# Splitting the context keys in late steps of the attention loop instead of ahead of it

### What is the reference?

```python
x = x + self_attention(layernorm(x))           # B=4, T=512, D=128, 16 heads of 64
x = x + cross_attention(layernorm(x), ctx)     # ctx: 4 x 154 x 128, 16 heads of 8
x = x + ffn(layernorm(x))                      # mixture gates, 128 -> 512 -> 128

# in the cross attention:
K = key @ Wk_w.T + Wk_b
energy = einsum('bhqd,bhkd->bhqk', Qh, Kh) / sqrt(8)
attn = softmax(energy, axis=1)                 # over the heads
```

### What was edited?

The four rounds of the key split leave the place between the weight split and the loop in POOL's queue. Each becomes a call at the end of one step: after `low_parts(n, 1)` for n = 7, 9, 10 and 11. Its operations stay the same. The wait for `w_pool` goes, and each call waits for its own step's `low_parts` and for its own last write. The buffers are those of before.

```diff
-            rows = slice(4 * XD, 8 * XD)
-            for g in range(XG):
+            def split_keys(n, g):
+                rows = slice(4 * XD, 8 * XD)
                 pool.wait_ge(key_raw, 2 * XG)
-                pool.wait_ge(w_pool, 3)
-                if g:
-                    pool.wait_ge(key_parts, 2 * g)
+                pool.wait_ge(lo_pool, 4 * n + 4)
                 pool.tensor_copy(k_stack[:, g, :], k_raw[:, g, :]).then_inc(key_parts, 1)
                 pool.wait_ge(key_parts, 2 * g + 1)
                 pool.tensor_tensor(k_stack[rows, g, :], k_raw[rows, g, :], k_stack[rows, g, :],
                                    ALU.subtract).then_inc(key_parts, 1)
-
-            pool.wait_ge(key_parts, 2 * XG)
+                pool.wait_ge(key_parts, 2 * g + 2)
@@
                 if n == 8:
                     split_values()
+                if n in (7, 9, 10, 11):
+                    split_keys(n, (7, 9, 10, 11).index(n))
```

### What does the profiler show before the change?

The page is one execution under the profiler, slowest core; times in us unless marked ns, Lnnn a source line. Parts: engine busy times, 40 slices in busy tenths (PEclk is TensorE's granted clock), DMA queues, the critical chain, the costliest instruction groups (busy, mean ns, idle before and its releaser), DMA issues.

```text
span 661.1 us, 17240 instructions
## 1 busy us (share of the span) xinstructions
PE 590.2 (89%) x7236; PEld 330.9 (50%) x7236; DVE 447.5 (68%) x701; ACT 371.0 (56%) x570; POOL 369.2 (56%) x295
## 2 busy tenths in 40 slices
PE   4769999999999999999999999878899999736795
PEld 1235655656565666666666654323366667412231
DVE  2647767678787878778787715677888888572532
ACT  2636666566565655565655522347888887426440
POOL 1487787678767676666767770006887667500000
PEclk9979999999999999999999999988999999755588
DMA  8522242242423232332323200000000000000001
GB/s 258 134 57 50 52 96 49 53 94 49 98 57 90 66 82 66 81 83 64 82 65 90 58 2 0 0 2 3 2 2 3 2 2 4 1 0 0 1 22 41
DMA packets 33311, 32.43 MB, mean 49 GB/s; under 512 B 5361, under 2 KB 31186, under 8 KB 33234
## 3 DMA queue, kind: packets, MB, share of 16 engines
q1 hardware_dynamic: 33234, 31.33, 19.1%
HBM read 5.04 MB, written 1.05 MB: 9 GB/s over the span
## 4 chain that ended last, share of the span: by engine, by line
PE 66%; DVE 19%; ACT 6%; issue 5%; POOL 3%; DMA 1%; POOLq 0%; SPq 0%; DVEq 0%; ACTq 0%
PE ps L1064 63%; DVE m_q L812 6%; DVE xsum L892 4%; PE ps L1217 2%; DVE xe L767 2%; DVE parts L767 1%; POOL r L398 1%; POOL k_stack L365 1%; ACT r L642 1%; ACT xe L623 1%; DVE r L1022 1%; DMA biases<-in_bias_qkv 1%; DVE r L854 1%; ACT xlog L632 1%; ACT r L715 1%
## 5 line engine op out<-in xcount | busy, mean ns | idle before, releaser
L398 POOL TENSOR_TENSOR r<-r 128x1024 f16<-128x1024 f32 x128 | 239.7, 1895 | 91.9 <-ACT r L536 91.9
L812 DVE TENSOR_REDUCE m_q<-ps 128x2 f32<-128x1024 f32 x128 | 156.4, 1222 | 68.4 <-PE ps L1064 68.4
L1064 PE MATMUL ps<-r 96*128 96x64 f16 (+3 forms) x1536 | 157.1, 260 | 5.2 <-ACT r L642 2.1
L536 ACT ACTIVATE r<-ps 128x1024 f32<-128x1024 f32 x128 | 126.3, 1011 | 51.4 <-PE ps L1064 51.2
L1064 PE MATMUL ps<-v_hi,r 128*128 128x65 f16 x2048 | 105.0, 194 | 4.5 <-POOL r L398 4.5
L1064 PEld LDWEIGHTS ps<-r 96*128 96x128 f16 (+3 forms) x1536 | 70.4, 100 | 72.2 <-ACT r L642 9.3
L1064 PEld LDWEIGHTS ps<-v_hi,r 128*128 128x128 bf16 (+1 forms) x2048 | 99.0, 98 | 12.2 <-issue 6.8
L1064 PE MATMUL ps<-v_lo,r 128*128 128x64 f16 x1024 | 100.9, 193 | 0.0
L1064 PEld LDWEIGHTS ps<-v_lo,r 128*128 128x128 bf16 x1024 | 94.2, 99 | 0.2
L883 DVE TENSOR_REDUCE xm<-ps 128x64 bf16<-128x1024 f32 x40 | 49.0, 1225 | 21.0 <-PE ps L1064 20.1
L428 POOL TENSOR_TENSOR xlog_lo<-xlog,xlog_hi 128x64 f16<-128x64 f32 x40 | 12.3, 307 | 84.5 <-ACT xlog L632 84.5
(11 more groups left out here) (196 smaller groups left out, 1055.5 us busy)
## 6 DMA issues: line engine op xcount, KB each, us to landing
r<-parts SPq DMA_DIRECT2D x96, 128.0 KB, 2.5
r<-xe SPq DMA_DIRECT2D x96, 128.0 KB, 2.5
xT<-in_x SPq DMA_DIRECT2D x4, 256.0 KB, 5.8
r<-m_row SPq DMA_DIRECT2D x64, 1.0 KB
out_T<-xT SPq DMA_DIRECT2D x4, 256.0 KB
r<-in_wo SPq DMA_DIRECT2D x1, 512.0 KB, 7.7
r<-in_wq SPq DMA_DIRECT2D x1, 384.0 KB, 4.0
r<-in_wk SPq DMA_DIRECT2D x1, 384.0 KB, 4.4
```

The lines of the kernel that those rows point to most:

```text
L398: pool.tensor_tensor(prob_lo[:, h, tiles, :], prob[:, h, tiles, :], prob_hi[:, h, tiles, :], ALU.subtract).then_inc(lo_pool, 1)
L536: act.activation(prob[:, h, 2 * half:2 * half + 2, :], st[half], ACT.Exp, scale=DH ** -0.5).then_inc(exp_done[half], 1)
L812: dve.tensor_reduce(m_q[:, slot, :, q], ps[:, 5:7, :], AX_X, ALU.max).then_inc(max_done, 1)
L1064: return pe.matmul(o, lhsT, rhs, start=start, stop=stop, skip_group_check=True)
```

### How fast was the old version?

| | before |
|---|---|
| time, median of 3 (lowest, highest) | 662.82 us (662.68, 664.25) |
| the profiled execution: its time, its span | 662.91 us, 661.1 us |
| PE busy | 590.2 us (89%) |
| DVE busy | 447.5 us (68%) |
| ACT busy | 371.0 us (56%) |
| POOL busy | 369.2 us (56%) |
| mean granted TensorE clock | 0.939 |

### What happened to the run time?

Faster: a run takes 0.92% less time than it did.

| | before | changed |
|---|---|---|
| time, median (lowest, highest), 13 executions each | 663.08 us (660.86, 664.25) | 655.99 us (654.62, 660.94) |
| ratio of the times, 95% interval | | 0.9908 (0.9885 to 0.993) |
| the profiled execution: its time, its span | 662.91 us, 661.1 us | 659.81 us, 658.0 us |
| mean granted TensorE clock in it | 0.939 | 0.937 |

The kernel became faster: 7.1 us between the medians, 6.1 us (0.92%) between the means, from which the ratio is formed. The medians and means differ because the changed kernel's times lie apart, some near 654.7 us and some near 659.8 us. So the traces explain 3.1 us directly, and the rest needs care.

A forecast was written before the change was run, and what follows sets the result against it. TensorE was taken to be held up by GpSimd where the change acts; 4.1 us of wait plus 2.1 us of clock gave 6.2 us saved, so 656.8 us, range 655.3 to 659.3 us.

The forecast's parts named there:

- the late steps are free: Steps 7, 9, 10, 11: splits of 2.3 us each delay subtractions about 1.5 us, within 3.2 us of room; loop keeps pace.
- The second term of the sum: The 5.13 us behind TensorE's idle stretch before the first value products: no idle time, no clock fall, about 2.1 us back.

The follow-up runs named there:

- changed again: The changed kernel with nothing altered, run for more executions and another trace: 657.33 us (median of 4), ratio 0.9918 against the kernel before.
- changed, third: The changed kernel with nothing altered, run once more for a third trace: 658.15 us (median of 6), ratio 0.992 against the kernel before.

### Why was the prediction right?

The three stretches of each trace, in us. Head: from the eviction of the remaining context keys (28.48 us in the kernel before) to pair 1's first subtraction (50.10 us). Loop: from there to the first read of the split keys (404.56 us). Rest: from there to the end of the span. The last column is how long the clock was at half ahead of that read, from 30 us on, and in which stretch.

| kernel (time of the profiled execution) | head | loop | rest | half clock |
|---|---|---|---|---|
| before (662.91) | 21.62 | 354.46 | 256.5 | 6.8, head |
| changed (659.81) | 16.81 | 356.17 | 256.1 | 3.4, head; 3.4, loop |
| changed again (657.01) | 16.81 | 356.24 | 253.3 | 3.4, head; 3.4, loop |
| changed, third (660.71) | 16.81 | 356.26 | 256.1 | 3.4, head; 3.4, loop |
| two groups ahead (657.75) | 15.14 | 356.25 | 256.2 | 3.4, loop |
| three groups ahead (659.93) | 16.74 | 356.17 | 256.5 | 3.4, loop |
| before, wait filled with matmuls (661.92) | 19.29 | 356.17 | 256.6 | 3.4, loop |
| split twice (662.10) | 21.65 | 355.07 | 255.0 | 6.8, head |

**The main cause is the 4.1 us in which TensorE waited for GpSimd in the first step of the loop.** The claim was that the key split, ahead of the loop in GpSimd's queue, delayed the first subtractions, and that TensorE waited 4.1 us for them. It held. With all four groups ahead the wait was 4.1 us, with three 1.6 us, with two or none there was no wait at all. The head of the changed kernel is 4.81 us shorter, in each of three traces.

**That the cost has a threshold held.** GpSimd's work counts only beyond the moment at which TensorE is ready. Two groups in the old place left no wait, so moving the other two alone removes all of it.

**That the late steps are free held.** With the split made in both places, the kernel took 662.2 us against 663.07 us, a ratio of 0.9994 (0.9978 to 1.0011); its trace shows 0.6 us more in the loop, from waits for VectorE. In the changed kernel the loop grew by 1.7 us, which is what its 3.4 us at half clock cost, so nothing is left for the late splits. I estimated 3.2 us of room ahead of the value products of pair 11 against a delay of 1.5 us; the delay was 1.8 us, 1.4 us were left, and TensorE did not wait.

**The second term of the sum was mis-sized.** I added 2.1 us for a clock that would no longer fall: "if no idle time comes, I expect no fall". The reason given for it was the idle time of the wait, and the size was near: with the 4.1 us wait kept but filled with unused matmuls, the clock stayed up and the head got 2.3 us shorter; with two groups ahead and no wait it got 6.5 us shorter, which is 4.1 + 2.4. But in all three traces of the changed kernel the clock fell all the same, at 35 to 40 us, with no wait for GpSimd there. TensorE's waits of 1.3 and 0.3 us for VectorE stand ahead of that fall, but they stand in every trace, and with two or three groups ahead the clock stayed up behind them; so what set off this fall is open. The head gained 4.8 us and not 6.2. And at about 117 us the clock fell in six of eight traces, and in neither of the two that keep the old wait unfilled. That costs 1.7 us (356.2 against 354.46 us). In these traces, then, the second term was not +2.1 us but +0.7 us in the head and -1.7 us in the loop. By the end of the loop the traces of the changed kernel are thus ahead by 3.1 us on these two stretches (4.81 - 1.71), of which the one first profiled shows 2.7 us at the read of the keys, since its head began 0.44 us later.

**That the predicted 656.8 us came so near the measured 655.99 us is in part luck.** Of the 7.1 us between the medians, the wait's 4.1 us and 0.7 us of clock are seen in the traces of the changed kernel, and 1.7 us are seen to be given back: 3.1 us in all. The other 4 us stand in no trace ahead of the end of the loop, where the prediction looked for its gain. The executions near 654.7 us, 8 of 23 of the changed kernel, took 2.3 to 6.0 us less than the three that were traced. One of 657.01 us was 2.8 us faster behind the loop than one of 659.81 us, with the mean clock there at 0.88 and not 0.85. The eight near 654.7 us had a mean clock of 0.944 to 0.949 over the whole kernel, which none of the 35 executions of the kernel before whose clock is known reached (0.935 to 0.942). Two of the 12 with the wait filled by unused matmuls did (0.949 and 0.950), without the change, and took 659.30 and 659.49 us. So set side by side at like clocks, the kernel that keeps the wait and the changed one differ by about the wait: 4.8 us between the medians at 0.949 to 0.950 (two and five executions), 4.2 us at 0.937 (two and seven). I take what goes beyond that, in the 7.1 us, to be how often an execution has the better clock, but it was not traced.

The kernel with two groups ahead shows the same doubt from the other side: the best head of all, yet a median of 660.42 us (5 executions, four of them with a mean clock of 0.937 to 0.939), against 657.33 us (4 executions) for the changed kernel in the same comparison. The intervals of their ratios overlap (0.9929 to 0.9979, 0.9894 to 0.9941), so a difference between the two kernels is not shown. How often an execution meets a favourable clock, and whether the change itself makes that likelier, stays open.

The Trainium skill's page "TensorE: Matmul & The Clock Gate", section "What's actually happening", says that the clock gate's measuring is free-running and does not reset when a kernel starts. Falls behind the loop whose places differ between executions of the same kernel (one at 428 us in the trace of 659.81 us and none there in that of 657.01 us) agree with it, but no run here tests it.

### What carries over to other kernels?

In a software pipeline, look at the first step by itself: an engine's queue may hold work there that nothing needs for a long time, while the engine that sets the pace waits for what stands behind it. Take out of that queue only as much as covers the wait (here moving two groups of the four would have done for the wait itself), and put it where the traces show the engine idle for as long as it lasts, or its consumer later than its result. Do not count on the clock for a gain of 2 us: it can fall elsewhere, and two traces of one and the same kernel differed by 2.8 us with no other difference found than the clock.

### What did the runs show of the hardware?

- **The clock can fall while the profile shows TensorE busy in every microsecond.** In the changed kernel it was busy for 4.00 of 4.00 us at 113 to 117 us, and the clock then was 0.57 at 117 to 121 us. From 113.77 to 117.10 us it ran eight pairs of small fp32 matmuls (the context values, 0.49 or 0.48 us for each pair). The Trainium skill's page "TensorE: Matmul & The Clock Gate", section "What's actually happening", gives idleness as the reason for the lower level. By the busy time that the profile shows, this trace disagrees; whether that busy time is what the chip goes by, no run here shows. The kernel before ran the same instructions with the clock at 1.00, so the instructions alone do not decide.
- **A small VectorE operation can wait for a GpSimd operation that it shares no data with.** The scaling of 96x4 fp32 elements took 0.16 us in the kernel before, 0.68 us in the changed one and 1.36 us in the one that splits twice. In the last two it ended within 0.05 us of the end of a GpSimd instruction of the key split (165.67 against 165.64 us for the copy, 169.62 against 169.59 us for the subtraction). GpSimd was held up too: its copy took 0.90 us and not 0.71 us behind a 0.35 us operation of VectorE. The Trainium skill's page "SBUF — State Buffer", section "SBUF: two separate sides", describes a port pair of the two engines that one instruction holds alone until it ends; the numbers agree. It went with waits of TensorE of 0.7 us in the kernel that splits twice, and with none in the changed kernel.
